# Cross-attention over three blocks: another order of the steps in the gated attention loop

### What is the reference?

```python
# gated block
a = layer_norm(ctx, ln_gamma, ln_beta)
Q, K, V = heads(x @ Wq.T), heads(a @ Wk.T), heads(a @ Wv.T)          # 16 heads of 16
s = where(mask, Q @ K.T * 16 ** -0.5, -inf)
x = x + tanh(gate) * (merge(softmax(s) @ V) @ Wo.T)
# twice, with its own weights: attention of 16 heads of 128 on the same ctx, one bias key and value appended
h = layer_norm(x); q = h @ wq + bq; k = ctx @ wk + bk; v = ctx @ wv + bv
x = x + softmax(q @ [k, bias_k].T / sqrt(128)) @ [v, bias_v] @ wo + bo
# MLP
x = x + gelu(layer_norm(x) @ w_fc1 + b_fc1) @ w_fc2 + b_fc2
```

### Which lines change?

TensorE: in step k of the gated loop the scores of pair k are issued first, then the fill, then the values of two pairs (from step 4, every second step), then the transposes of pair k-2, then the output product; values come one step later than before, and the loop has one step more. ScalarE: the exponentials of pair k come first in step k, then the key copy of the same step's fill (before: of the step before), the copies of values and transposes, and the weight splits last. VectorE: the maxima of pair k stand ahead of the scaling of pair k-1, and the fill of step k is taken in step k instead of k+1.

```diff
--- before.py
+++ after.py
@@ -537,20 +537,20 @@
 
             gated_keys(0)
             gated_rows()
-            for k in range(G0 + 2):
-                if k >= 2:
-                    transposes(k - 2)
+            for k in range(G0 + 3):
+                if k < G0:
+                    gated_scores(k)
+                if k == 0:
+                    gated_keys(1)
                 if k == 1:
-                    gated_keys(1)
-                    gated_scores(k)
                     pe.wait_ge(c_lo, 1)
                 fill(GATED_FILL.get(k, []))
-                if k < G0 and k != 1:
-                    gated_scores(k)
-                if k >= 3 and k % 2 == 1:
-                    gated_values((k - 3) // 2)
                 if k >= 4 and k % 2 == 0:
-                    gated_output((k - 4) // 2)
+                    gated_values((k - 4) // 2)
+                if 2 <= k < G0 + 2:
+                    transposes(k - 2)
+                if k >= 5 and k % 2 == 1:
+                    gated_output((k - 5) // 2)
             fill(END_FILL[0]["values"])
             gated_output(NG0 - 1)
 
@@ -775,18 +775,18 @@
             splits_hi(GATED_AT - 1)
 
             for k in range(G0 + 3):
+                if k < G0:
+                    exponentials(k, s0[:, k % 2], -1.0, SEQ)
+                if k == 0:
+                    gated_keys_hi(1)
+                fill_hi(GATED_FILL.get(k, []))
                 if k >= 4 and k % 2 == 0:
                     g = (k - 4) // 2
                     act.wait_ge(pv_mm, k - 2)
                     act.activation(a0[:, g, :], a_ps[:, g * P:(g + 1) * P], ACT.Copy).then_inc(a0_cp, 1)
                 if 2 <= k < G0 + 2:
                     copy_transposed(k - 2)
-                if k == 1:
-                    gated_keys_hi(1)
-                fill_hi(GATED_FILL.get(k - 1, []))
                 splits_hi(GATED_AT + k)
-                if k < G0:
-                    exponentials(k, s0[:, k % 2], -1.0, SEQ)
 
             for l in range(LAYERS):
                 first, last = l * LP, (l + 1) * LP - 1
@@ -974,14 +974,13 @@
             dve.tensor_tensor(half(flat(wvL[:, 0]), 0), half(wv_raw[:, 0, :], 0), as_f32(half(flat(wvH[:, 0]), 0)),
                               ALU.subtract).then_inc(wv_lo[0], 1)
             gated_values_copy()
-            for k in range(G0):
-                if k >= 1:
+            for k in range(G0 + 2):
+                if 1 <= k < G0:
                     gated_maxima(k)
-                fill_lo(GATED_FILL.get(k - 1, []))
+                if 1 <= k <= G0:
+                    normalise(k - 1)
                 if k == 1:
                     gated_keys_lo(1)
-                normalise(k)
-            for k in range(G0 - 1, G0 + 2):
                 fill_lo(GATED_FILL.get(k, []))
             fill_lo(END_FILL[0]["values"])
```

### What does the profiler show before the change?

One profiled execution on the slowest core, in us unless ns is written; L12 is line 12 of the kernel. 1 busy time (PEld: TensorE's weight loads), 2 busy tenths in 40 slices (PEclk: granted clock), 3 DMA queues, 4 the chain that ended last, 5 costly groups with the idle time before them and its releaser, 6 DMA issues.

```text
span 152.9 us, 3298 instructions; the slowest of 8 cores (148.1 to 152.9 us)
## 1 busy us (share of the span) xinstructions
PE 143.2 (94%) x1088; PEld 129.4 (85%) x1088; DVE 104.6 (68%) x328; ACT 101.3 (66%) x275; POOL 73.0 (48%) x78
## 2 busy tenths in 40 slices
PE   7788599999999999999979999999999999999992
PEld 7665368877778999999969989999999999979992
DVE  2448355876857569878298893757998998853471
ACT  3534655799778669879776767565979667636550
POOL 3404654389536009847595990001977966300000
PEclk9999758999999999999999999999999999999999
DMA  5889999999999237999894794003939322000000
GB/s 91 199 233 277 147 227 197 220 160 329 302 135 289 112 88 228 122 287 106 279 330 154 169 317 174 32 4 83 396 66 239 117 69 69 4 0 0 4 0 34
DMA packets 9265, 24.04 MB, mean 157 GB/s; under 512 B 1168, under 2 KB 2064, under 8 KB 8992
## 3 DMA queue, kind: packets, MB, share of 16 engines
q1 hardware_dynamic: 9248, 23.82, 61.0%
HBM read 23.67 MB, written 0.15 MB: 156 GB/s over the span
## 4 chain that ended last, share of the span: by engine, by line
PE 52%; DMA 22%; DVE 6%; ACT 5%; issue 5%; SPq 4%; POOL 3%; ACTq 0%; DVEq 0%
DMA wv_raw<-wv 11%; PE ring L434 6%; DMA wo_raw<-wo 6%; PE a_ps L586 6%; PE ring L268 6%; PE ring L270 6%; PE ring L269 6%; PE pt_ps L495 4%; ACT pr L719 4%; DVE pr L868 3%; DMA beta_rows<-beta_s 3%; DMA bv_s<-bv_rows 2%; PE ring L668 2%; PE o_ps L268 2%; PE o_ps L270 2%
## 5 line engine op out<-in xcount | busy, mean ns | idle before, releaser
L1086 POOL TENSOR_TENSOR woL<-wo_raw,woH 128x512 fp32r<-128x512 f32 x15 | 19.3, 1283 | 28.4 <-DVE woH L908 28.4
L1078 POOL TENSOR_TENSOR wvL<-wv_raw,wvH 128x512 fp32r<-128x512 f32 x15 | 19.9, 1335 | 13.3 <-ACT wvH L710 13.3
L1078 POOL TENSOR_TENSOR wkL<-wk_raw,wkH 128x512 fp32r<-128x512 f32 x16 | 20.7, 1308 | 7.2 <-ACT wkH L710 7.1
L868 DVE TENSOR_SCALAR_CACHE_REDUCE pr<-pr,rs 128x256 f32<-128x256 f32 x48 | 21.1, 477 | 0.8
L268 PE MATMUL ring<-ctxH,wkH 128*128 128x256 f32 x64 | 19.0, 297 | 0.0
L719 ACT ACTIVATE pr<-sc,nb 128x257 f32<-128x257 f32 x32 | 14.9, 476 | 4.4 <-DVE nb L861 4.2
L495 PE MATMUL pt_ps<-ident,pr 128*128 128x128 f32 x96 | 15.7, 288 | 2.3 <-DVE pr L868 2.1
L270 PE MATMUL ring<-ctxH,wkL 128*128 128x256 f32 x64 | 17.8, 279 | 0.0
L269 PE MATMUL ring<-ctxL,wkH 128*128 128x256 f32 x64 | 17.8, 279 | 0.0
L727 ACT ACTIVATE pt<-pt_ps 128x512 f32<-128x512 f32 x24 | 14.2, 592 | 5.0 <-PE pt_ps L495 4.9
L434 PE MATMUL ring<-hT,wq_raw 128*128 128x128 f32 x128 | 16.9, 275 | 0.0
(11 more groups left out here) (123 smaller groups left out, 375.7 us busy)
## 6 DMA issues: line engine op xcount, KB each, us to landing
wv_raw<-wv SPq DMA_DIRECT2D x8, 512.0 KB, 8.0
wk_raw<-wk SPq DMA_DIRECT2D x8, 512.0 KB, 8.2
wq_raw<-wq SPq DMA_DIRECT2D x8, 512.0 KB, 6.9
wo_raw<-wo SPq DMA_DIRECT2D x16, 256.0 KB, 5.3
beta<-beta_rows SPq DMA_DIRECT2D x8, 256.0 KB, 8.1
w_s<-w SPq DMA_DIRECT2D x2, 1024.0 KB, 9.7
w0o_s<-w0o SPq DMA_DIRECT2D x1, 512.0 KB, 12.6
rows_b<-out_rows SPq DMA_DIRECT2D x1, 384.0 KB, 14.0
```

The source lines that it names most:

```text
L868: t = dve.tensor_scalar(pr[:, s % 2, h, 0:SEQ], pr[:, s % 2, h, 0:SEQ], rs[:, s % 2, h:h + 1], None, ALU.mult, ALU.add, accum_out=told[:, ...
L1078: pool.tensor_tensor(half(flat(lo[:, n % WSLOTS]), h), half(raw[:, n % 2, :], h), as_f32(half(flat(hi[:, n % WSLOTS]), h)), ALU.subtract). ...
L1086: pool.tensor_tensor(half(flat(woL[:, n % 2]), h), half(wo_raw[:, :], h), as_f32(half(flat(woH[:, n % 2]), h)), ALU.subtract).then_inc(wo_ ...
```

### How fast was the old version?

| | before |
|---|---|
| median of 3 runs | 154.99 us (154.59 to 156.05) |
| profiled execution | 154.69 us, span of its slowest core 152.9 us |
| spans of the 8 cores | 148.1 to 152.9 us |
| busy: TensorE matmul | 143.2 us (94%) |
| busy: VectorE, ScalarE, GpSimd | 104.6, 101.3, 73.0 us |
| mean DMA rate | 157 GB/s |

### What was expected?

The prediction took TensorE to bound the gated loop, with ScalarE nearly as full. Its terms, -0.9 + 0.6 + 0.3 us, came to about zero: 155.0 us, range 153.2 to 157.0.

### Did it help?

Slower: a run takes 1.2% more time than it did.

The changed kernel takes 157.38 us (median of 21 runs, 155.35 to 159.79) against 154.99 us before (median of 21 runs too). The ratio to the kernel before is 1.0115, 95% interval 1.0091 to 1.0139: about 1.8 us slower, or some 156.8 us. The ratio leaves out disturbed runs, so it is smaller than that of the medians. In the runs that it compares, the mean span of all cores is 152.45 us, against 150.50 us in runs of the kernel before that were compared later (on another chip it had 151.07 us, so a difference of means from two sets of runs is good to about half a microsecond): the loss is on the mean core, and not only on the slowest.

A forecast was written before the change was run, and what follows sets the result against it.

The forecast's parts named there:

- slower rival: In the four key steps the dependence ring exceeds the round and full ScalarE falls behind: 157 us; chance of slower 0.28.
- TensorE sets the pace and reordering the same matmuls cannot shorten that: Gated loop: from the third step TensorE is almost never idle, 3.0 us a round, so another order cannot shorten it.
- A gain of 0.9 us at the start of the loop and before the last transposes: Waits removed in the gated loop: 0.7 us before the first transposes and 0.24 us before the last.
- 0.6 us of new wait before the last values: Step 10: only one output product stands between last transposes and values, so the 0.59 us copy adds 0.6 us wait.
- 0.3 us of stalls from the ring of transposes, exponentials, key copy and copy: Inside the gated loop: this dependence chain takes nearly 3 us, the length of a round; 0.3 us allowed for stalls.
- the ring: Gated loop: transposes release exponentials, then key copy, then transposed-tile copy, which releases the next transposes; nearly 3 us.
- Full speed coming back earlier in a closer stream: TensorE at clock 0.61 in the start-up stretch might regain full speed earlier; left in the range, without a size.

### Why the prediction missed the slowdown

The forecast was 155.0 us, most likely within 1% of before, and slower by over 1% with a chance of 0.28. The measured ratio is 1.0115 (1.0091 to 1.0139), about 1.8 us slower. That is some 156.8 us, inside the stated range of 153.2 to 157.0 us but at its upper end, which the forecast had kept for its slower rival; the median of the runs, 157.38 us, lies just above it.

The main cause is that TensorE waits in the gated loop for ScalarE's copies of the transposed tiles. The change put transposes at the end of TensorE's step and, on ScalarE, the exponentials and the key copy ahead of the copy of the transposed tile. With ScalarE's copies moved ahead of its exponentials and nothing else changed, 1.30 us of waits went from the trace, and as much on all eight cores. The loop, from the first value projection to the transposes of the normed rows behind it, had taken 31.5 to 31.8 us on the four cores that stayed at full clock (the kernel before: 29.5 to 31.2 us on seven); it then took 29.9 to 30.0 us on four cores and 30.3 and 30.7 us on two; the last two ran part of it at half clock. With TensorE also kept busy during the wait for the first value weights, the kernel took 155.05 us, ratio 1.0001 (0.9961 to 1.0041).

- **"TensorE sets the pace and reordering the same matmuls cannot shorten that": right.** Before, rounds took 3.0 to 3.1 us almost without waits. No order of the same work could win much there, and any hand-over that became longer would show at once. It did: 3.52 us a round in steps 4 and 5, of which 0.20 and 0.51 us went with the waits.
- **A gain of 0.9 us at the start of the loop and before the last transposes: right in kind, a little too large.** The waits for scaled probabilities that it summed went on every core, but they were 0.2 to 1.6 us a core before, 0.8 us in the mean of the eight; the 0.24 us before the last transposes stood on two cores only. Three cores got a new wait of 0.2 to 0.5 us for the row maxima in step 3, a term that the sum did not have.
- **0.6 us of new wait before the last values: right.** On core 3 the last values start 0.94 us after the output product ahead of them, where a projection follows such a product after 0.25 us: 0.7 us.
- **0.3 us of stalls from the ring of transposes, exponentials, key copy and copy: this is the step that failed.** It cost 1.30 us. In the kernel before, the copy was done 2.38 us after the transposes began and the next transposes came after 3.07 us; the key copy stood behind it, and in the middle of the loop each such distance was 3.07 to 3.12 us on that core. The ring was sized well, nearly 3 us against 2.89 to 3.11 us in the trace. But it was compared with a full round of 3.0 us, and TensorE does not leave a full round to the copy. The values stand ahead of the transposes in even steps alone: there they need the copy about 0.6 us before the transposes do, and from the transposes of an even step to those of the odd step behind it is shorter than a round. With the waits gone, TensorE left 2.69 us up to the values of step 4, 2.63 us up to the transposes of step 5 and 2.37 us up to the values of step 8, ahead of which no scores are left; the ring took 2.89, 3.11 and 2.97 us. Step 4 lost 0.20 us, step 5 0.51 us and step 8 0.59 us.
- **The sum with the measured sizes.** -0.8 + 0.7 + 1.3 is 1.2 us, with up to 0.5 us more on the cores that waited for row maxima, where the forecast had -0.9 + 0.6 + 0.3. In the mean of the full-clock cores the loop became 1.3 us longer (31.6 against 30.3 us).
- **The rival, 157 us by that ring with ScalarE falling behind: this is what came, but not by ScalarE being full.** Of the four steps with a key copy, three had a ring too long for the place where the copy was next needed, by 0.2 to 0.6 us. From the scores of pair 4 to those of pair 7 ScalarE had been busy for 9.01 of 9.21 us; in the changed kernel it was for 8.34 of 10.35 us. It stood idle until the transposes came, and then ran two exponentials and a key copy ahead of the copy that TensorE waited for.
- **Full speed coming back earlier in a closer stream, a possibility left to the range: the other way round.** On three of the eight traced cores TensorE ran longer at half clock (0.50, 1.2 GHz; on each from 18 to 28 us without a break), and their loop took 35.6 to 35.8 us instead of 31.5 to 31.8; in the trace of the kernel before one core did, for less long (a mean clock of 0.61 from 16 to 22 us and 0.82 from 22 to 28 us). In the compared runs 8 of 80 core records have a mean clock of 0.967 or less, and none of 96 of the kernel before. With products of zeros on TensorE in the idle time ahead of the first value weights there were none of 56 (over all runs 4 of 80, against 28 of 168 without them), and the ratio fell from 1.0115 to 1.0067 (1.0025 to 1.0110); since the intervals overlap, how much of the 1.8 us this is stays open. The mean core was still 1.6 us slower than that of the kernel before with the same products, so the half clock is not the main cause of the loss that every core has; in the time of the slowest core its share is not shown. Why the changed order stays at half clock longer was not settled.

The Trainium skill, "ScalarE: Activation LUTs", section "What ACT_TABLE_LOAD costs", gives an ACTIVATE with immediate scale and bias 186 ns plus 0.833 ns an element, with about 93 ns of overlap back to back. For the 512-element copy that is an estimate of 612 ns, and some 520 ns in a queue. The trace agrees roughly: 594 ns each, and 0.48 us from start to start. The terms of the ring were thus known well enough; it was the comparison with a round that was wrong.

### What carries over to other kernels?

When steps are shifted on one engine, write down for every wait the chain that releases it, and compare it with the distance in that very step, not with an average round: here the distance was 2.63 us from one step to the next where the round was 3.0 us, and steps at the end, with part of their work gone, are shorter still (2.37 us). On an engine that works in order, put first what the bounding engine waits for (here the copy that frees the transposes' PSUM tensor), and behind it the work that has two buffers and a step of slack (here the exponentials). A round without idle time on the bounding engine has little to win from another order, and every hand-over to lose.

### What did the runs show of the hardware?

Cores with the same program differ in the granted clock of one stretch. In the changed kernel's trace, as the list of cores with span and mean clock shows, three have a lower clock and a longer span than the rest, which are at 0.989 to 1.000 and 149.9 to 153.3 us:

```profile
core 1: 154.5 us, clock 0.955
...
core 4: 150.0 us, clock 1.000
core 5: 154.7 us, clock 0.954
core 6: 154.8 us, clock 0.965
```

On core 6 TensorE had stood idle 0.46 and 1.60 us shortly before the clock fell, at about 17.8 us; from 18 to 28 us it was busy for 10.00 of 10 us at a granted clock of 0.50, and so it was on cores 1 and 5. Core 1 fell after idle times of 0.40 and 1.11 us at the same place; core 2, idle 0.47 and 1.07 us, stayed at 1.00. So idle time stood ahead of each fall but did not settle whether the clock fell, and a busy engine did not get full speed back at once.

The Trainium skill, "TensorE: Matmul & The Clock Gate", section "What's actually happening", says that activity releases the throttle; the fall after idle time agrees with it; the ten busy microseconds at 0.50, on cores 1, 5 and 6, do not.
